# Attention: the residual state read in place by TensorE, its chunk loop written out, row sends one chunk earlier

### What is the reference?

```python
x = x + _msa(_layernorm(x, ln1_w, ln1_b), w_qkv, w_proj)          # 128 batches, 32 tokens, 16 heads of 8
x = x + _moe_mlp(_layernorm(x, ln2_w, ln2_b), gate_w, gate_b, w1, w2)   # 8 experts, top 1

def _msa(x, w_qkv, w_proj):
    ...
    attn = jnp.einsum('bhnd,bhmd->bhnm', q, k) * (1.0 / np.sqrt(DK))
    attn = jax.nn.softmax(attn, axis=-1)
    y = jnp.einsum('bhnm,bhmd->bhnd', attn, v)
    y = y.transpose(0, 2, 1, 3).reshape(b, n, d)
    return y @ w_proj
```

### What does the change do?

The buffer `y_near`, its copy and its semaphore are gone; the residual matmul takes its weights from `ys` at a stride. TensorE's loop over chunks 2 to 13 is written out. A routing group's rows may be sent five chunks after the group's last chunk, instead of six.

```diff
-        y_near = mem.sb("y_near", [P, 2, GR, P])
...
-                def bring_near(k):
-                    if k >= 2:
-                        pool.wait_ge(p_mm, k - 1)
-                    g.tensor_copy(y_near[:, k % 2].rearrange("p g (q n) -> p g q n", q=BG),
-                                  ys[:, :, :, 2 * k:2 * k + 2].rearrange("p q n g -> p g q n")).then_inc(near_in, 1)
-
                 for c in range(NC):
-                    if c >= 1:
-                        bring_near(c - 1)
-                    placed = sum(2 * S.SIZES[n] for n in range(GROUPS) if S.last[n] + 6 <= c)
+                    placed = sum(2 * S.SIZES[n] for n in range(GROUPS) if S.last[n] + 5 <= c)
                     if sent < placed:
                         pool.wait_ge(s_mm, c + 1)
...
-                bring_near(NC - 1)
                 inverse_root(GROUPS - 2)
...
                     pe.wait_ge(ot_out, c + 1)
-                    pe.wait_ge(near_in, c + 1)
...
-                        last = mm(ps_p[:, g * WIDE:(g + 1) * WIDE], y_near[:, k, g, :], late.turn_gate[:], start=False, stop=True)
+                        last = mm(ps_p[:, g * WIDE:(g + 1) * WIDE], ys[:, :, :, GR * c + g], late.turn_gate[:], start=False, stop=True)
...
-                with nc.tensor.Fori(1, NC // 2 - 1) as i:
-                    body(i * 2, 0, i)
-                    body(i * 2 + 1, 1, i)
+                for c in range(2, NC - 2):
+                    body(c, c % 2, c // 2)
```

More of the change, by code:

```diff
@@ L1338, in attend_route_experts @@
                  "max_done", "sub_done", "v_out", "on_done", "x2_done", "summed", "row_ends", "hot_done", "slots_done",
-                 "own", "heads", "v_read", "scoring", "rows_made", "g_mm", "g_out", "near_in")
+                 "own", "heads", "v_read", "scoring", "rows_made", "g_mm", "g_out")
         (qk_mm, v_mm, s_mm, t_mm, o_mm, ot_mm, p_mm, r_mm, qk_out, exp_done, t_out, ot_out,
          rooted, act_own, max_done, sub_done, v_out, on_done, x2_done, summed, row_ends, hot_done, slots_done,
-         own, heads, v_read, scoring, rows_made, g_mm, g_out, near_in) = (mem.sem("t_" + n) for n in names)
+         own, heads, v_read, scoring, rows_made, g_mm, g_out) = (mem.sem("t_" + n) for n in names)
         def tiles_of(n):
```

### What does the profiler show before the change?

How to read it: one execution, slowest core, us unless ns; L and a number is a source line. 1 busy time by engine, 2 the same in 40 slices (tenths; PEclk the granted TensorE clock), 3 DMA queues, 4 the chain that set the end, 5 groups by cost and what they waited for, 6 DMA issues and landing times. The chain is left out here.

```text
span 532.4 us, 24128 instructions
## 1 busy us (share of the span) xinstructions
PE 479.3 (90%) x9062; PEld 397.0 (75%) x9062; DVE 355.8 (67%) x1276; ACT 326.9 (61%) x821; POOL 243.3 (46%) x590
## 2 busy tenths in 40 slices
PE   4799999999999998999999987899889886699992
PEld 4689999999977445666665776688778676699992
DVE  5778788887887656677666545679888873434440
ACT  4555555555556934666656665778777774587770
POOL 3644444444461001243545446544777756455552
PEclk9899999999999999999999999999999997899998
DMA  9271000000000384332150004300111144254200
GB/s 260 65 249 31 0 0 0 0 0 0 0 1 2 84 160 82 69 58 61 52 164 2 1 2 165 154 2 1 52 52 45 55 131 139 64 150 127 64 33 8
DMA packets 24208, 34.39 MB, mean 65 GB/s; under 512 B 3632, under 2 KB 17973, under 8 KB 23768
## 3 DMA queue, kind: packets, MB, share of 16 engines
q1 hardware_dynamic: 21376, 27.23, 18.9%
q0 software_dynamic: 2784, 6.56, 3.4%
HBM read 25.98 MB, written 8.26 MB: 64 GB/s over the span
## 5 line engine op out<-in xcount | busy, mean ns | idle before, releaser
L223 ACT ACTIVATE den_v<-ps_g,floor 128x128 f32<-128x128 f32 x124 | 45.4, 368 | 44.0 <-PE ps_g L254 39.9
L268 PE MATMUL ps_g<-buf_b,v_pad 128*32 128x128 f32 x1984 | 67.7, 278 | 0.9 <-issue 0.6
L254 PE MATMUL ps_g<-buf_a,u_pad 128*32 128x128 f32 x1984 | 65.9, 273 | 0.1
L1400 POOL DMA_INDIRECT out<-buf_d,token_i x39 | 38.6, 989 | 35.5 <-DVE buf_c L1921 23.6
L254 PEld LDWEIGHTS ps_g<-buf_a,u_pad 128*32 128x32 f32 x1984 | 53.0, 110 | 0.4 <-DVE u_pad L340 0.3
L268 PEld LDWEIGHTS ps_g<-buf_b,v_pad 128*32 128x32 f32 x1984 | 51.5, 112 | 1.7 <-DVE v_pad L362 0.8
L746 PE MATMUL ps_h<-buf_c,up 128*128 128x512 f32 x96 | 49.1, 607 | 0.6 <-DVE buf_c L1019 0.4
L362 DVE RECIPROCAL v_pad<-ps_g 128x32 f32<-128x32 f32 x124 | 38.8, 334 | 14.7 <-PE ps_g L260 12.4
L1407 POOL TENSOR_TENSOR vb<-vn,row_mask 128x1024 f32<-128x1024 f32 x16 | 30.2, 1893 | 29.2 <-PE ps_o L1517 21.2
L1614 PE MATMUL ps_ss<-xT,buf_d 128*128 128x128 f32 x312 | 43.0, 283 | 0.5 <-issue 0.4
L205 POOL TENSOR_SCALAR held_u<-inv_u 128x8 f32<-128x8 f32 x124 | 24.6, 198 | 39.9 <-DVE inv_u L371 39.2
(11 more groups left out here) (371 smaller groups left out, 1253.7 us busy)
## 6 DMA issues: line engine op xcount, KB each, us to landing
cw_b<-cw_d SPq DMA_DIRECT2D x16, 512.0 KB, 7.8
buf_c<-sorted_x SPq DMA_DIRECT2D x39, 136.0 KB
buf_b<-in_x_t SPq DMA_DIRECT2D x4, 512.0 KB, 6.5
buf_d<-in_x_nt SPq DMA_DIRECT2D x1, 2048.0 KB, 10.8
x<-in_w SPq DMA_DIRECT2D x1, 2048.0 KB, 7.6
buf_b<-in_w SPq DMA_DIRECT2D x1, 2048.0 KB, 13.2
buf_a<-in_x SPq DMA_DIRECT2D x3, 512.0 KB, 5.4
sorted_x<-nobody SPq DMA_DIRECT2D x1, 1088.0 KB, 11.6
```

The source lines that it names most:

```text
L223: fn(den_v[:, h, :], ps_v[h], ACT.Relu, bias=floor[:]).then_inc(v_den, 1)
L254: last = mm(ps_v[h][32 * j:32 * j + 32, :], u_pad[:, h, j, 32 * i:32 * i + 32], K[:, t * D:(t + 1) * D], start=i == 0, stop=i == TI - 1)
L268: last = mm(ps_u[h][32 * c:32 * c + 32, :], v_pad[:, h, c, 32 * i:32 * i + 32], KT[:, b * N:(b + BG) * N], start=i == 0, stop=i == TI - 1)
L1400: g.indirect_dma_start(out, bass.IndirectOffsetOnAxis(ap=token_i[:, d:d + 1], axis=0), yb[:, k, :], None, bounds_check=T - 1, oob_is_err=F ...
```

### What were the times without the change?

| | |
|---|---|
| time, median of 3 runs | 535.1 us (532.94 to 536.69) |
| the profiled execution | 534.16 us, span 532.4 us |
| TensorE matmul busy | 479.3 us (90%) |
| VectorE busy | 355.8 us (67%) |
| ScalarE busy | 326.9 us (61%) |
| GpSimd busy | 243.3 us (46%) |
| hardware DMA queue q1 | 27.23 MB, 18.9% of 16 engines' span |
| instruction queues q8 and q14 | 0.41 and 0.19 MB |

### What did the forecast say?

TensorE was taken to set the pace in the attention stage. Jump 1.9, register waits 0.4 and earlier sends 0.7 made 3 us, with up to 2 more from mix gaps: about 531.5 us, range 525.5 to 537.5.

### What happened to the run time?

The edit cost 2.4% of the run time.

The kernel after took 547.6 us (median of 10 runs, 546.1 to 550.5) beside 535.1 us before (median of 10 runs in the same sessions). The ratio is 1.0236, with a 95% interval of 1.0211 to 1.0262: slower by 12.5 us, where 3.6 us less were forecast and the range ended at 537.5.

The account below looks back on a forecast made before the run.

Parts of the forecast that it names:

- the sends as a gain: Expert loads: sending one chunk earlier lets the first start perhaps 0.5 to 1 us earlier; 0.7 us in the sum.
- The standstill early in the experts stage: Early experts stage: the chain stands still 4.51 us behind something not an engine, taken to be traffic of the expert loads.
- A misread gap: TensorE's mix, second chunk of a turn: about half a microsecond, 3.0 us in six gaps, read as reading-in of code; kept.
- The jump's 0.4 us gaps: TensorE's jump back, ahead of the rank matmul: about 0.4 us each, 1.9 us in five, gone with the loop written out.
- the 2.3 us put down for the jump: TensorE's loop written out: wins 1.9 us of jump gaps and perhaps 0.4 us more for register-valued waits.
- The forecast that it would stay hidden: Residual matmul's weights at a stride of 32 elements: load expected hidden; dense it takes 190 ns under a 279 ns matmul.
- the strongest way to a slower time: Strided weight load at 380 ns instead of 190: 64 loads add up to 12 us, less 3 gained, near 544 us.
- The forecast of no gain: GpSimd's copy, 16 times 628 ns: removing it gains nothing by itself, since nothing waited for it.

### Why was the prediction wrong?

**The main cause.** Sending one chunk earlier made GpSimd wait for slots that VectorE computes only in the same even chunk, and so moved two indirect DMAs onto that chunk's mix on TensorE, a run of 64 small matmuls (32 rows by 36 columns each). The mix, 0.8 to 1.0 us before, took 3.0 us in four of the five even chunks from 6 on and 1.7 us in the first. With the sends alone moved up in the kernel before, the time rose from 533.3 to 547.5 us; with the sends alone put back in the kernel after, it fell to 532.5 us. With the sends issued behind the spreading of the values, which put them ahead of the mix but no earlier in time than before, the stretch from the scores of chunk 6 to those of chunk 15, where the whole loss lies, fell from 66.9 to 53.8 us (54.1 before).

That it is the meeting, and not the earlier sending as such or the waiting for slots, shows in the eight traces together (the two kernels and six variants). Of their 104 mixes of chunks 2 to 14, the 29 into which a send's record on GpSimd reached took 1.0 to 3.4 us from their first matmul to the end of their last; the other 75 took 0.77 to 0.88 us. Among the long ones are mixes of the kernel before under sends that had waited for no slots; among the short ones are mixes of the kernel after just behind its early sends (that at 390.71, the last send over at 390.36).

**The sum of the loss.** That stretch grew by 12.8 us. The mixes of chunks 6, 8, 10, 12 and 14 take 13.7 us in place of 4.4, which is 9.3 us. Two other chunks, 7 and 13, take 8.7 and 7.6 us where their neighbours 9 and 11 take 6.25, another 3.9 us. The rest nearly cancels: on balance the odd chunks are some 0.6 us shorter than before (no jump, no gap in their mix), and the even ones 0.4 us longer outside the mix, by the strided load. In chunk 7 the second send runs on into the scores, so that 7 of their 64 matmuls take 1.27 us, where all 64 take 1.07 us elsewhere:

```profile
369.18 0.97 POOL L1387 DMA_INDIRECT sorted_x<-rows,slot_i  x1 [0.30 <-issue]
...
369.24 0.93 PE L1482 MATMUL ps_ss<-km,qs 32*32 32x128 f32 x7
370.51 1.48 PE L1482 MATMUL ps_ss<-km,qs 32*32 32x128 f32 x57 [0.33 <-issue]
```

Besides, the granted clock fell in chunks 7 and 13, each time behind a mix with idle gaps (0.83 from 368 to 378 us, 0.78 from 414 to 421.7); in chunks 9 and 11, behind such mixes too, it stayed at 1.00. In the next two rows the first is of the kernel after, the second of the one with its sends put back; the last three columns are the granted clock, the DMA share and GB/s:

```profile
368.00:378.00 10.00, 9.02 (x196) 7.41 (x186) 6.00 (x19) 5.64 (x14) 5.76 (x6) 0.83 0.16 58
```

```profile
368.00:378.00 10.00, 9.74 (x241) 8.38 (x214) 9.17 (x26) 7.14 (x18) 7.24 (x6) 1.00 0.10 32
```

A clock of 0.83 in the mean is part of the stretch at 1.2 GHz and the rest at 2.4.

**The step that failed: the sends as a gain.** The prediction counted the earlier sends as 0.5 to 1 us won, since expert loads could start earlier, and asked neither what a send waits for nor what it meets. What the earlier sends did was cost 14 to 15 us (533.3 to 547.5 us when they alone were moved up, 547.6 to 532.5 when they alone were put back). Both things stood in the trace of before: VectorE makes the slots of a group in the even chunk itself (in chunk 10 at 391.09 us, with that chunk's mix beginning at 391.76), so five chunks behind the group leaves no slack where six left one chunk. Nor did the change as a whole get the gain from its sends. The first expert load starts 10.7 us behind the scores of chunk 15 both in the kernel after (440.23 against 429.54) and with the sends put back (427.18 against 416.46); the last thing the loads waited for in the kernel after was the early tables that VectorE makes, not the sends. Only in the kernel before, with the sends alone moved up, did that distance shrink with them, from 12.1 to 11.2 us, while that kernel as a whole lost 14 us. The standstill early in the experts stage, which the prediction hoped to shorten, stayed as it was (4.51 us before, 4.54 after); what it waits for was not tried.

**A misread gap.** The gaps of half a microsecond in the mix were read as the reading-in of code, because the last chunk, straight-line already, had them too. They belong to the sends. In the last chunk a send lies under them too, from 421.15 to 422.11, with a gap at 421.35. In the kernel before no mix of chunks 2 to 6, ahead of the first send, has one, and in that of chunk 11 TensorE stops at 397.64, as the second send, issued at 396.70, ends. With the loop written out and no sends inside the chunks, the mix of chunk 9 took 0.77 us in one piece. Had this been read so, the question of where the moved sends would fall would have asked itself.

**The loop.** The jump's 0.4 us gaps went, as forecast, but the 2.3 us put down for the jump (1.9 for its gaps and 0.4 for waits on register values, a term that no run shows) were not won: with the loop alone written out the kernel took 534.4 us beside 533.3 (ratio 1.0028, 1.0002 to 1.0053). What TensorE saves in the odd chunks (6.46 us from chunk 9 to 10, in place of 6.83) it loses in the even ones (5.63 from 10 to 11, in place of 5.34), where it now reaches the mix (at 391.00) before the second send is over (at 391.25). The written-out code itself costs next to nothing: 13 more packets on the instruction queue, 0.41 to 0.62 MB. The Trainium skill, Runtime: NRT & Kernel Launch, Instruction fetch mechanics, says that code comes in blocks of 16 KiB while the engine works and that a block boundary is mostly hidden; the trace agrees, 13 packets for 0.21 MB and no mix of chunks 2 to 5 in the kernel after with a gap.

**The strided load.** The forecast that it would stay hidden failed on the engine and held in the time of one run. The load takes 304 ns in place of 190, and the two residual passes of a tile 0.44 us in place of 0.23 (two matmuls, from the timelines), 0.42 us per chunk. Yet with the loop written out, reading the state in place cost nothing: 534.1 us against 534.4. Part of it replaced gaps that the sends had made (3.6 us of gaps in the mix became 1.3). Where no send meets the mix its price can be seen: chunk 10 took 5.60 us with the strided load and the sends put back, 5.19 with the dense load and no sends inside the chunks. So the strongest way to a slower time, which the prediction put at 544 us by this load, named the right direction and the wrong part of the change; that 544 lies near the measured 547.6 is chance. The Trainium skill, SBUF — State Buffer, Door 1: The DMA port swizzle, says that SBUF is read in lines of 16 bytes, so that four float32 elements is as far as a stride is free; the trace agrees, with 304 ns against 190 at a stride of 32.

**The copy on GpSimd.** The forecast of no gain is not borne out clearly. With the sends put back, all the rest of the change together came to 0.9979 (0.9949 to 1.0010). But two runs that differ only by the copy and its wait, both with the loop written out, the strided load and the sends six chunks behind, took 534.1 us with the copy and 532.5 without, a difference of 1.6 us (0.4 to 2.9 at 95%). The stretch was no shorter without it (54.27 us against 53.85); the first expert load came 10.7 us behind the scores of chunk 15 in place of 12.1. Why is not shown.

### What carries over to other kernels?

Before work on an engine off the critical path is moved earlier, look up when its inputs are made and which work of the limiting engine it will then meet: an issue that waits for its data starts as soon as the data comes (here 0.8 us behind it), and here that was the worst moment of the chunk. In this kernel GpSimd's indirect DMAs held up runs of small matmuls, the mix and once the scores, and not the matmuls with 128x128 weights; so try them beside such wide matmuls first. When several parts of a change begin at different times, a table of stage starts tells them apart before any run.

### What did the runs show of the hardware?

An indirect DMA issued by GpSimd can hold up TensorE with no wait between them in the program. During the two sends in chunk 8 of the kernel after, TensorE passes five or six records of the 36-column matmuls and then idles about 0.47 us, until 0.55 us after the second send's record ends; the mix takes 3.0 us under them, and 0.77 us in one piece where the sends are over. The profile books the idle time as "issue". The scores, with 128 columns and 32x32 weights, were held up in the same way in chunk 7. The matmuls with 128x128 weights, beside which the sends lay before, show no such gaps: with the sends put back, TensorE has no idle time from 388.0 to 390.6 us, the time of both sends of chunk 10.

It is not the moving of the rows alone: from 391.1 to 392.0 us of that run the DMA engines are 43% busy, and the mix that begins at 391.15 goes through in 0.77 us. Nor does added code go with it: with the sends alone moved up, in looped code, the instruction queue moved the same 25 packets as before. Which part of the chip GpSimd's issuing and TensorE share was not tried and stays open, and so does whether the size of the matmul or the number of instructions per time decides.
